# Step-size bias and skip term moved into TensorE's products in a state-space layer with a gated feed-forward

**Profiler page.** The page is one execution under the profiler, slowest core; times in us unless marked ns, Lnnn a source line. Parts: engine busy times, 40 slices in busy tenths (PEclk is TensorE's granted clock), DMA queues, the critical chain, the costliest instruction groups (busy, mean ns, idle before and its releaser), DMA issues. The chain is left out here.

```text
span 238.8 us, 3445 instructions
## 1 busy us (share of the span) xinstructions
PE 208.8 (87%) x854; PEld 145.7 (61%) x854; DVE 193.3 (81%) x388; ACT 170.2 (71%) x494; POOL 175.9 (74%) x166
## 2 busy tenths in 40 slices
PE   8534974878988889779999999999999999999995
PEld 3223843744657654447675876577775677678674
DVE  2528989999999899999999999999889996624420
ACT  4879999999998987778679977867763660340220
POOL 0449568999999999999999999999999558200000
PEclk9955999599999999999999999999999999999999
DMA  6686999688830320023363201203000000000000
GB/s 186 213 196 194 289 428 370 180 342 247 336 104 4 110 88 0 6 83 92 126 252 88 73 15 55 62 0 108 5 0 22 1 4 22 0 0 0 22 3 22
DMA packets 26963, 25.96 MB, mean 109 GB/s; under 512 B 1080, under 2 KB 25920, under 8 KB 26304
## 3 DMA queue, kind: packets, MB, share of 16 engines
q1 hardware_dynamic: 26656, 25.59, 32.8%
q10 hardware_dynamic: 288, 0.16, 0.2%
HBM read 24.56 MB, written 1.18 MB: 108 GB/s over the span
## 5 line engine op out<-in xcount | busy, mean ns | idle before, releaser
L663 PE MATMUL psU<-wup,hnT 128*128 128x352 f32 (+1 forms) x320 | 104.8, 466 | 5.9 <-ACT hnT L824 2.7
L688 ACT ACTIVATE psA<-delta,aneg 128x127 f32<-128x127 f32 x256 | 77.6, 357 | 7.3 <-DVE psH L949 7.0
L1049 POOL TENSOR_TENSOR dbu<-du,bb 128x1024 f32<-128x1024 f32 (+1 forms) x33 | 75.9, 2319 | 7.6 <-DVE du L459 5.7
L949 DVE TENSOR_TENSOR_SCAN psH<-psA,dbu 128x512 f32<-128x512 f32 x64 | 76.1, 1218 | 4.4 <-ACT psA L688 3.3
L663 PEld LDWEIGHTS psU<-wup,hnT 128*128 128x128 f32 x320 | 57.1, 190 | 36.0 <-issue 5.0
L542 PE MATMUL psD<-wdn,hT 128*128 128x256 f32 x224 | 51.2, 379 | 0.9 <-issue 0.9
L542 PEld LDWEIGHTS psD<-wdn,hT 128*128 128x128 f32 x224 | 41.9, 190 | 7.9 <-issue 1.1
L832 ACT ACTIVATE tg<-psU 128x352 f32<-128x352 f32 x40 | 18.4, 459 | 30.2 <-PE psU L663 29.8
L959 DVE TENSOR_TENSOR prod<-psH,cc 128x1024 f32<-128x1024 f32 (+1 forms) x33 | 39.0, 1184 | 0.7
L1021 DVE SCALAR_TENSOR_TENSOR ag<-tg,psU 128x352 f32<-128x352 f32 x40 | 20.5, 513 | 10.9 <-ACT tg L832 10.4
L871 DVE SCALAR_TENSOR_TENSOR hcat<-psU,wtok,ag 128x176 f32<-128x176 f32 x64 | 22.4, 392 | 4.6 <-PE psU L663 4.6
(11 more groups left out here) (112 smaller groups left out, 212.2 us busy)
## 6 DMA issues: line engine op xcount, KB each, us to landing
cc<-brows SPq DMA_DIRECT2D x16, 512.0 KB, 4.0
bb<-brows SPq DMA_DIRECT2D x3, 2048.0 KB, 7.1
wup<-in_w_up SPq DMA_DIRECT2D x2, 1408.0 KB, 11.8
wdn<-in_w_down SPq DMA_DIRECT2D x1, 1664.0 KB, 16.6
x_sb<-in_x SPq DMA_DIRECT2D x4, 256.0 KB, 5.8
bb<-brows SPq DMA_DIRECT2D x1, 1024.0 KB, 5.5
out<-outb SPq DMA_DIRECT2D x8, 128.0 KB, 1.7
bb<-brows SPq DMA_DIRECT2D x1, 768.0 KB, 6.3
```

Of the source, the lines that this page charges most:

```text
L663: last = pe.matmul(psU[:, bank, 0:cols], hnT[:, b % 2, k, lh * P:(lh + 1) * P], w, start=(k == 0), stop=(k == KT - 1))
L688: last = act.activation(dst[:, j, h, 1:], delta[:, b % 2, h, l0 + 1:l1], ACT.Exp, scale=aneg[:, h * DS + s0 + j:h * DS + s0 + j + 1])
L949: dve.tensor_tensor_scan(psH[:, i % 2], psA[:, i % DA_RING], part(dbu, DBU_RING, i, i + 1), 0.0, ALU.mult, ALU.add).then_inc(s_scan, 1)
L1049: pool.tensor_tensor(by_state(part(dbu, DBU_RING, m0, m1)), du[:, b % 2, :, l0:l1].unsqueeze(1).broadcast_to(shape), bb[:, b % 2, s0:s0 + ...
```

**Old kernel.**

| what | value |
|---|---|
| median of 3 runs | 242.11 us (240.61 to 243.68) |
| the profiled execution | 240.65 us |
| its span | 238.8 us |
| TensorE (PE) busy | 208.8 us, 87% of the span |
| VectorE (DVE) busy | 193.3 us, 81% |
| ScalarE (ACT) busy | 170.2 us, 71% |
| GpSimd (POOL) busy | 175.9 us, 74% |
| mean granted TensorE clock | 0.957 of full |

**Task.**

```python
# state-space layer over 4 sequences of 256 steps, 256 channels, 16 states each
u = silu(conv(in_proj_w @ ctx) + conv_b)
dt_lo, Bm, Cm = split(x_proj_w @ u)                 # 8, 16 and 16 rows
delta = softplus(dt_proj_w @ dt_lo + dt_proj_b)     # the step size and its bias
state = state * exp(delta * A) + delta * u * Bm     # along the 256 steps
y = (sum over states of state * Cm + D * u) * silu(layernorm(x))   # D * u: the skip term
x = x + tanh(g_xattn) * y
h = layernorm(x)
# feed-forward: 2 shared and 8 routed experts of 176, all computed, the top 2 weighted in
x = x + tanh(g_ffn) * ffn(h)
```

**Change tried.** The bias of the step size becomes a ninth row of `w_dt`, against a row of ones in `xdbl`, so TensorE's product holds it; Relu and Abs then need no bias per half and run once over both halves. For tiles 0 to 3 the skip term D * u is a product of a diagonal matrix with u, summed by TensorE with the tile; tiles 4 to 7 keep the task `skip`. In `variance` a product and a negation become one operation. The lists of the five engines are ordered anew.

```diff
 # TensorE, dt
-                        last = pe.matmul(split(soft(i))[:, h, :], wdt[XROWS:XM, h * P:(h + 1) * P],
-                                         xdbl[XROWS:XM, l0:l1], start=True, stop=True)
+                        last = pe.matmul(split(soft(i))[:, h, :], wdt[XROWS:XB, h * P:(h + 1) * P],
+                                         xdbl[XROWS:XB, l0:l1], start=True, stop=True)
 # TensorE, y_sum
                     if i == 0:
-                        pe.wait_ge(s_uD, 1)
-                        pe.matmul(psB, ident[:, :], uD[:, :, :], start=False, stop=True).then_inc(s_ys, 1)
+                        pe.wait_ge(s_diag, 1)
+                        pe.wait_ge(s_u, 1)
                     else:
                         take_sum(s_yg, i + 1)
-                        pe.wait_ge(s_uD, i + 1)
-                        pe.matmul(psB, ident[:, :], uD[:, :, :], start=True, stop=False)
                         pe.wait_ge(*added(part_end(i) - 1))
                         for j in range(NS):
-                            last = pe.matmul(psB, ident[:, :], total_of(i)[:, j], start=False, stop=(j == NS - 1))
-                        last.then_inc(s_ys, 1)
+                            pe.matmul(psB, ident[:, :], total_of(i)[:, j], start=(j == 0), stop=False)
+                    for h in range(EH):
+                        last = pe.matmul(psB[:, h, :], diag[:, h, :], u[:, b % 2, h, half * P:(half + 1) * P],
+                                         start=False, stop=(h == EH - 1))
+                    last.then_inc(s_ys, 1)
 # ScalarE, dt_out
-                    for h in range(EH):
-                        last = act.activation(drel[:, h, l0:l1], split(soft(i))[:, h, :], ACT.Relu,
-                                              bias=par[:, PC_DTB + h:PC_DTB + h + 1])
-                    last.then_inc(s_relu, 1)
+                    act.activation(drel[:, :, l0:l1], split(soft(i)), ACT.Relu).then_inc(s_relu, 1)
                     act.wait_ge(s_relu, i + 1)
-                    for h in range(EH):
-                        last = act.activation(split(soft(i))[:, h, :], split(soft(i))[:, h, :], ACT.Abs,
-                                              bias=par[:, PC_DTB + h:PC_DTB + h + 1])
-                    last.then_inc(s_abs, 1)
+                    act.activation(soft(i), soft(i), ACT.Abs).then_inc(s_abs, 1)
 # ScalarE, once
+                elif task == "diagonal":
+                    act.wait_ge(d_id, 16)
+                    act.wait_ge(d_par, 16)
+                    for h in range(EH):
+                        last = act.activation(diag[:, h, :], ident[:, :], ACT.Copy, scale=par[:, PC_D + h:PC_D + h + 1])
+                    last.then_inc(s_diag, 1)
 # VectorE, load
+                    dve.memset(xdbl[XROWS:2 * XROWS, :], 1.0).then_inc(s_ones, 1)
 # GpSimd, variance
-                    pool.wait_ge(s_rs2, 2 * i + 1)
-                    pool.tensor_tensor(ve2[:, r], mv2[:, r, 0], rs2[:, r], ALU.mult).then_inc(s_rs2, 1)
-                    pool.wait_ge(s_rs2, 2 * i + 2)
-                    pool.tensor_scalar(nb2[:, r], ve2[:, r], -1.0, None, ALU.mult).then_inc(s_nb2, 1)
+                    pool.wait_ge(s_rs2, i + 1)
+                    pool.tensor_scalar(nb2[:, r], mv2[:, r, 0], rs2[:, r], -1.0, ALU.mult, ALU.mult).then_inc(s_nb2, 1)
```

ScalarE's list up to the first tile's normalisation, before and after (the other four lists are moved about in the same way):

```diff
-        load:0 project_out:0 z_sum:0 project_out:1 tanh_u:0 skip:0 xproj_out:0 z_square:0 tanh_u:1 dt_out:0
-        soft_exp:0 log_1:0 xproj_out:1 soft_log:0 dt_out:1 first:0 soft_exp:1 scan:0 log_1:1 z_norm:0 scan:1
-        scan:2 soft_log:1 z_gate:0 scan:3 scan:4 decay:0 project_out:2 z_sum:1 tanh_u:2 z_sum:2 scan:5 scan:6
-        xproj_out:2 scan:7 scan:8 dt_out:2 z_square:1 soft_exp:2 scan:9 log_1:2 scan:10 soft_log:2 scan:11
-        scan:12 skip:1 norm:0 scan:13 scan:14 to_features_out:0 project_out:3 tanh_u:3 gate:0 logits_out:0
+        load:0 project_out:0 z_sum:0 project_out:1 tanh_u:0 z_square:0 xproj_out:0 tanh_u:1 dt_out:0 soft_exp:0
+        log_1:0 xproj_out:1 soft_log:0 dt_out:1 soft_exp:1 log_1:1 first:0 scan:0 diagonal:0 z_norm:0 scan:1
+        scan:2 soft_log:1 project_out:2 tanh_u:2 z_gate:0 scan:3 scan:4 xproj_out:2 z_sum:1 z_sum:2 decay:0
+        scan:5 scan:6 dt_out:2 scan:7 scan:8 soft_exp:2 log_1:2 z_square:1 z_square:2 scan:9 scan:10 soft_log:2
+        z_sum:3 norm:0 scan:11 scan:12 to_features_out:0 scan:13 z_norm:1 scan:14 gate:0 logits_out:0
```

More of the change, by code:

```diff
@@ L40 @@
 XM = XROWS + DR
+XB = XM + 1
 WARM = (6, 11, 1)
@@ L137 @@
         xproj:0 dt:0 rows_c:0 rows_c:1 xproj:1 dt:1 rows_c:2 fetch:0 fetch:1 fetch:2 rows_c:3 xproj:2 dt:2
-        rows_c:4 rows_c:5 rows_c:6 xproj:3 dt:3 rows_c:7 rows_c:8 finish:0 rows_c:9 rows_c:10 rows_c:11 xproj:4
+        rows_c:4 rows_c:5 rows_c:6 rows_c:7 xproj:3 dt:3 rows_c:8 finish:0 rows_c:9 rows_c:10 rows_c:11 xproj:4
         dt:4 finish:1 rows_c:12 rows_c:13 finish:2 rows_c:14 rows_c:15 finish:3 finish:4 finish:5 finish:6
@@ L142 @@
     "TensorE": """
[L143 to L152, removed]
@@ L153 @@
-        up:59 up:60 turn:22 down:20 turn:23 up:61 up:62 down:21 down:22 down:23 up:63 up:64 up:65 to_tokens:7
-        up:66 turn:24 up:67 up:68 to_features:7 up:69 up:70 turn:25 up:71 turn:26 up:72 turn:27 down:24 down:25
-        down:26 down:27 up:73 up:74 turn:28 up:75 up:76 up:77 turn:29 up:78 up:79 down:28 turn:30 down:29
+        project:0 project:1 xproj:0 dt:0 xproj:1 dt:1 project:2 xproj:2 prod:1 dt:2 prod:3 prod:5 prod:7 y_sum:0
+        to_tokens:0 project:3 to_features:0 up:0 up:1 up:2 up:3 up:4 y_sum:1 up:5 xproj:3 up:6 turn:0
@@ new lines @@
+        to_tokens:1 turn:1 up:7 dt:3 up:8 up:9 down:0 turn:2 turn:3 down:1 down:2 down:3 project:4 to_features:1
+        up:10 up:11 y_sum:2 up:12 up:13 up:14 to_tokens:2 up:15 up:16 up:17 up:18 y_sum:3 up:19 to_features:2
+        turn:4 up:20 turn:5 to_tokens:3 up:21 turn:6 up:22 turn:7 down:4 down:5 xproj:4 up:23 up:24 down:6
+        down:7 turn:8 up:25 up:26 turn:9 up:27 dt:4 up:28 to_features:3 up:29 up:30 to_tokens:4 up:31 up:32
+        down:8 turn:10 down:9 up:33 up:34 turn:11 up:35 up:36 down:10 turn:12 down:11 up:37 up:38 to_features:4
@@ new lines @@
+        turn:13 up:39 up:40 up:41 turn:14 up:42 to_tokens:5 turn:15 up:43 up:44 down:12 down:13 down:14 down:15
+        turn:16 up:45 up:46 up:47 turn:17 up:48 to_features:5 up:49 up:50 turn:18 up:51 up:52 down:16 turn:19
+        up:53 up:54 down:17 down:18 down:19 up:55 turn:20 to_tokens:6 up:56 up:57 up:58 to_features:6 up:59
+        up:60 turn:21 up:61 down:20 down:21 turn:22 up:62 turn:23 down:22 down:23 up:63 up:64 up:65 to_tokens:7
+        up:66 turn:24 up:67 up:68 turn:25 to_features:7 up:69 up:70 turn:26 up:71 up:72 down:24 down:25 turn:27
@@ L156 @@
+        up:73 up:74 down:26 turn:28 up:75 up:76 down:27 up:77 up:78 turn:29 up:79 down:28 turn:30 down:29
         turn:31 down:30 down:31
@@ L164 @@
[L164 to L178, removed]
@@ L179 @@
-        hidden:31
+        load:0 project_out:0 z_sum:0 project_out:1 tanh_u:0 z_square:0 xproj_out:0 tanh_u:1 dt_out:0 soft_exp:0
[3 more added lines that the diff above has]
+        z_sum:3 norm:0 scan:11 scan:12 to_features_out:0 scan:13 z_norm:1 scan:14 gate:0 logits_out:0
@@ new lines @@
+        project_out:3 tanh_u:3 scan:15 z_gate:1 gate:1 scan:16 gate:2 decay:1 scan:17 scan:18 skip:4 xproj_out:3
+        scan:19 hidden:0 gate:3 hidden:1 scan:20 dt_out:3 soft_exp:3 log_1:3 gate:4 scan:21 scan:22 hidden:2
+        scan:23 hidden:3 scan:24 soft_log:3 scan:25 scan:26 norm:1 to_features_out:1 scan:27 scan:28 gate:5
+        logits_out:1 project_out:4 scan:29 scan:30 gate:6 gate:7 scan:31 gate:8 tanh_u:4 scan:32 decay:2 gate:9
+        scan:33 scan:34 norm:2 to_features_out:2 hidden:4 gate:10 hidden:5 hidden:6 logits_out:2 z_norm:2
@@ new lines @@
+        hidden:7 gate:11 scan:35 scan:36 z_gate:2 scan:37 scan:38 xproj_out:4 gate:12 norm:3 scan:39 hidden:8
+        gate:13 hidden:9 scan:40 dt_out:4 gate:14 to_features_out:3 scan:41 soft_exp:4 gate:15 log_1:4 scan:42
+        logits_out:3 soft_log:4 gate:16 skip:5 hidden:10 scan:43 scan:44 gate:17 scan:45 norm:4 decay:3
+        hidden:11 gate:18 scan:46 z_square:3 hidden:12 scan:47 scan:48 gate:19 hidden:13 to_features_out:4
+        skip:6 gate:20 logits_out:4 hidden:14 gate:21 hidden:15 z_norm:3 scan:49 scan:50 gate:22 scan:51 scan:52
@@ new lines @@
+        z_gate:3 norm:5 scan:53 scan:54 hidden:16 gate:23 hidden:17 gate:24 to_features_out:5 gate:25
+        logits_out:5 hidden:18 gate:26 scan:55 scan:56 skip:7 scan:57 scan:58 hidden:19 gate:27 scan:59 scan:60
+        gate:28 norm:6 gate:29 to_features_out:6 hidden:20 gate:30 hidden:21 scan:61 scan:62 logits_out:6
+        hidden:22 hidden:23 gate:31 gate:32 gate:33 hidden:24 norm:7 gate:34 to_features_out:7 hidden:25 gate:35
+        hidden:26 logits_out:7 gate:36 gate:37 hidden:27 hidden:28 gate:38 gate:39 hidden:29 hidden:30 hidden:31
@@ L182 @@
```

(59 more changed lines are left out.)

**Effect.** Change in run time: +0.67%.

The kernel takes 243.26 us after the change (242.87 to 243.97, 20 runs), beside 242.12 us before (240.43 to 244.21, 20 runs): 1.1 us slower by the medians. The ratio is 1.0067, with a 95% interval of 1.0040 to 1.0093, so 1.0 to 2.3 us slower. The profiled execution took 242.90 us, its span is 241.1 us.

A forecast was written before the change was run, and what follows sets the result against it. TensorE is full from 160 us; before, the scan's pace on three engines feeds it. Head 0.7 us, ScalarE 0 to 1 us and GpSimd 1 us sum to about 2 us: 240.1 us, range 236.8 to 243.4 us.

The forecast's parts named there:

- What bounds the kernel: TensorE is full from 160 us; in 40 to 60 us the scan's pace on VectorE, ScalarE and GpSimd decides its supply.
- What the operations save: Some 5 us of ScalarE's time and 2 us of GpSimd's go; TensorE's own work stays.
- The head: At the start, before the full stage: about 0.7 us of gain.
- ScalarE's term: Before 60 us: half of some 5 us saved, mostly spent again on z sums and squares, leaving 0 to 1 us.
- GpSimd's 1 us: One operation less in each of eight normalisations saves 2 us, perhaps 1.5 us ahead of 175 us; 1 us counted.
- The other side: Reordered queues start the scan later, so every tile reaches TensorE later: about 244 us; slower by over 2%: chance 0.07.

The follow-up runs named there:

- the first four experiments: Operations alone (241.49 us), lists alone (245.52 us), whole change with two ScalarE tasks put back later (241.73 us), whole change with extra TensorE products (243.19 us).

**Why the prediction was wrong.**

The prediction was 240.1 us, 2.0 us faster than before; measured was a loss of 1.1 us by the medians (242.12 to 243.26 us). **The main cause that the runs show is the place of two ScalarE tasks in the new lists, which costs 1.5 us.** The squares of the third sequence's z and the sums of the fourth's were taken ahead of the first tile's normalisation, where ScalarE has no gap. Put back to later places, with all else of the change kept, the kernel took 241.73 us instead of 243.26 us, and the first tile's normalised rows reached the feed-forward 1.52 us earlier (47.00 instead of 48.52 us), the last output 1.39 us earlier. With the squares alone put back (242.60 us) the rows came as early, at 47.03 us. With both put back the change is about even with the kernel before (241.73 beside 242.39 us), still not 2 us faster; a further 1 to 2 us that the new lists lose behind the first tile has no shown cause.

- *What bounds the kernel.* The prediction said that from 160 us TensorE is full, and that the end moves only if its feed-forward work starts earlier or fills earlier holes. Between kernels with the new lists that held: the last chain is TensorE alone from 179 us, and the 1.52 us of the first tile came out as 1.39 us at the end. Against the kernel before an earlier start was not enough: the first feed-forward product started 1.88 us earlier (49.03 instead of 50.91 us), but ScalarE's first step of the feed-forward, `tg`, came 0.14 us later, since 3.4 us of decay factors and a normalisation of z stood between the two, where 1.4 us of other work had, and the last output came 2.30 us later. From that step to the last output the traces with the old lists take 182.8 to 183.8 us and those with the new lists 184.9 to 185.1 us (187.6 us in the one with extra TensorE products). Which tasks cost that was not tried.
- *What the operations save.* TensorE's diagonal products cost what the identity products had, 2.4 us of busy time in both, as foretold. ScalarE's saving was sized too large. The prediction added up mean durations, but in the traces one operation starts before the last has ended: the two skip operations of a tile, 393 ns each on average, take 0.68 us together. By busy time Relu and Abs of the three whole pieces fell by 1.4 us (4.9 to 3.5 us) where it had 1.95 us, the skip terms by 2.7 us where it had 3.1 us, and all of ScalarE by 3.1 us (170.2 to 167.1 us) where it had some 5 us.
- *The head.* It gave 0.7 us. The first piece's step size was 1.30 us earlier (13.16 instead of 14.46 us) and the first scan 1.00 us earlier (17.39 instead of 18.39), but scan 8 only 0.57 us earlier and scan 12 already 1.27 us later (47.45 instead of 46.18). So the head gained more than foretold, and by scan 12 none of it was left.
- *ScalarE's term, 0 to 1 us of gain: this is the step that failed.* The prediction saw that the new order brings z sums and squares into the full stage and let them spend "most of" what the operations gave. They spent more than all of it: VectorE stood idle for 1.96 us ahead of scan 12, and the two tasks alone cost about 1.5 us. Busy time was set against busy time over the whole stage. But a task put ahead of the one that releases TensorE delays that release, here by 1.52 us of the 2.33 us that the two tasks take, and work saved elsewhere in the stage does not pay it back there.
- *GpSimd's 1 us.* Its busy time fell by 1.1 us. With the operations alone, in the old lists, the kernel took 241.49 us beside 242.39 us: all gains of the operations together are 0.9 us by the medians where the sum had 2 us, with an interval from none to 2.3 us. How that splits was not tried, so GpSimd's term is neither confirmed nor refuted.
- *The other side.* The prediction's rival was a scan that starts late, with 244 us. The time came near, but not by this: the first scan started 1.00 us earlier.

The two by two of operations and lists, by the medians: 242.39 us with both old, 241.49 with new operations alone (and a third buffer for u), 245.52 with new lists alone, 243.26 with both new. The runs at a mean granted clock of 0.963 to 0.965 give the same order: 240.59 to 240.97, 240.00 to 240.21, 245.19 (one run) and 242.90 to 243.19 us, and 241.30 and 241.83 us with both new and the two tasks late. By the medians the lists cost 1.8 us with the new operations and 3.1 us with the old ones, at the like clock about 1 us more. The two moved tasks are about 1.5 us of it; what else in the lists costs the rest was not tried.

The granted clock was the rival cause. After the change the first eight feed-forward products took 5.07 us, and TensorE had stood idle for 2.19 us just before them; with extra products in such holes they took 2.63 us, but then eight that started 7.76 us later took 5.06 us, and the median stayed at 243.19 us. The traces say why: in both kernels TensorE's next products waited for the step behind `tg`, 0.54 us with the half clock and 2.98 us with the full one, and ScalarE took `tg` directly after a table load, not after a wait for TensorE. With the two tasks put back the gain shows at an equal mean clock: 241.43 to 242.78 us beside 243.13 to 243.55 us, at 0.957 to 0.958.

**What to carry to other kernels.**

When all queues are ordered anew together with a change of operations, take the two apart: here the operations alone gave 241.49 us and the lists alone 245.52 us, and a sum over the operations could not see that. Ask of every task that moves forward which release it now stands ahead of. Such a task costs up to its whole length, until another wait takes over: here two tasks of 2.33 us cost 1.52 us, because with them gone the normalisation waited for GpSimd instead. Where the last chain has no holes, that reaches the end (1.39 us here). Read this from the timeline around the release, not from the busy share of the stage.

**What the runs showed of the hardware.**

- The kernel before scatters with the clock that TensorE is granted: in the 25 runs beside the first four experiments those with a mean granted clock of 0.964 took 240.59 to 240.97 us, those with 0.957 240.71 to 242.39 us, and those with 0.950 or 0.951 242.75 to 244.16 us. That is more than the change is worth, while the kernel after it took 242.87 to 243.97 us at 0.949 to 0.972. In the trace of the whole change the granted clock was 0.50 of full from 48 to 53 us and 1.00 from 60 to 190 us; it fell while TensorE stood idle for 2.19 us, after 2.80 us of idle time and 0.41 us of work; eight products of the same size took 5.07 us in the first of these stretches and 2.63 us in the second. The Trainium skill's page "TensorE: Matmul & The Clock Gate", section "What's actually happening", has two levels, 1.2 and 2.4 GHz; the trace agrees with 0.50 and 1.00 of full.
- Loading ScalarE's table took 1.28 us, and the first `tg` started 1.29 us after the load did (52.19 to 53.48 us); the operation ahead of the load had ended at 52.17 us. The Trainium skill's page "ScalarE: Activation LUTs", section "What ACT_TABLE_LOAD costs", has 1283 ns for the load and 1380 ns more for a drain; the load agrees, the second part does not show in this trace, and the measurement decides.
